# Adding DMAs for half of the squared differences, more placements on VectorE, and a merge table laid anew, in an eight-core audio tower

## The chip, the cores and the metric

The kernel runs on the 8 cores of one Trainium2 chip in one launch. Each core takes 8 of the 64 sequences (80 rows of 512 values) and computes the whole network for them, weights included; the cores exchange nothing. The metric is the device time of the slowest core in microseconds, as the median of several runs. The profile shows one execution on its slowest core (core 0).

## The reference

The reference is a tower of one patch embedding and four pairs of attention and feed-forward block on 512 channels. What the change touches is the second feed-forward block. Its two weight matrices (2048 x 512 and 512 x 2048) are quantised inside the computation: for each block of 64 neighbouring weights sixteen shrunken scales are tried, and the one with the least squared error is kept.

```python
def mse_quant_dequant(w):                       # blocks of 64 along the input, 5 bits, QMAX = 15
    wb = w.reshape(O, I // 64, 64)
    base = jnp.maximum(jnp.max(jnp.abs(wb), -1, keepdims=True), 1e-08) / QMAX
    for s in np.linspace(0.4, 1.0, 16):
        scale = base * s
        deq = jnp.clip(jnp.round(wb / scale), -QMAX, QMAX) * scale
        err = jnp.sum((deq - wb) ** 2, axis=-1, keepdims=True)
        # keep the scale with the least err
    return (jnp.clip(jnp.round(wb / best_scale), -QMAX, QMAX) * best_scale).reshape(O, I)
h = jnp.maximum(x @ quant(w_fc).T, 0.0)
out = (h * h) @ quant(w_proj).T
```

The two weight matrices of the third feed-forward block are quantised to three values in groups of 64 (here: the ternary jobs). The rest of the network is matmuls with weights as they are, norms, rotary embeddings, softmax and a mixture of eight experts.

## The kernel before

Two threads of work run side by side on each engine. The *row thread* (the list `steps`) is the network itself: projections, attention and feed-forward blocks for the core's 80 rows, with weights that SyncE loads into a ring of five slabs of 1 MB. The *quantising thread* (the list `quant`) prepares the weights of the second and third feed-forward block, which the row thread needs late. A step has a part for each engine (`pe`, `act`, `dve`, `pool`), and the two lists are merged for TensorE, ScalarE and VectorE by a table of numbers, `ORDER`: so many slices of the row thread, then so many of the quantising thread, in turns. Each engine works through its merged list strictly in order, and semaphores hold the engines together. GpSimd takes its parts of the quantising thread first.

The quantising thread begins with eight *jobs* of 128x2048 float32 weights (32 groups of 64 in each partition), four for each matrix. A job runs so:

- `Amax` (L1448) takes the greatest magnitude of each group on VectorE, `Magnitudes` (L1476) writes |w| into `v` on ScalarE, `Scaled` (L1496) multiplies `v` by 25 steps over the unit of its group on VectorE. Candidate k has then the step n = 10 + k.
- For each of the 16 candidates, `Place` (L1531) writes the clipped and rounded level of each element as a byte into `r`, on ScalarE as 15 minus the level (L1548), or on VectorE as the level itself (L1557). Which, is set by `DVE_JOBS` and `DVE_PLACES`: two candidates (5 and 11) of the jobs 4 to 7.
- `Differ` (L1559) keeps v - n r in two PSUM halves of 1024 columns on TensorE. It takes the last candidate's term out (L1586) and adds the new one (L1593), four matmuls of 512 columns for each half, with the bytes read as fp8 and scaled identities as weights, which GpSimd writes at the start (`Steps`, L1508).
- `Squared` (L1597) squares each half on ScalarE into a buffer `d` of 128x2048 (L1611), one of four in turns. Where the level was placed as 15 minus itself, the bias of the square puts that right.
- `Sum` (L1614) adds the squares of each group on VectorE (L1630) into `errs`.
- `Choose` (L1632) finds the least of the sixteen sums for each group, `Dequant` (L1659) rounds the weights to the chosen scale on VectorE, and `TurnHalf` (L1680) transposes them on TensorE, copies them back on ScalarE and stores them to HBM, from where the row thread loads them.

`int5_units` (L1915) writes this as a software pipeline over 128 candidates: at its step s candidate s is placed, s - 1 is differed (`DIFFER_AT`), s - 2 squared (`SQUARE_AT`) and s - 3 summed (`SUM_AT`). Squaring a candidate waits until the buffer of four candidates earlier has been summed. A half of PSUM is free for the next candidate when ScalarE has squared it.

Behind the eight jobs come twelve ternary jobs (`ternary_units`), whose weights GpSimd loads with casting DMAs (`NarrowLoad`, L1721). On GpSimd the quantising thread holds, before the change, `Steps`, one wait for the constants and these loads.

Of the kernel before, what the change touches and what calls it, by code (L numbers as in the profile page):

```python
# [24 lines left out]
ALU, ACT, AX = mybir.AluOpType, mybir.ActivationFunctionType, mybir.AxisListType.X  # L25

# [8 lines left out]
GROUP = 64  # L35
JOBW = 2048
JG = JOBW // GROUP
# [16 lines left out]
    ],  # L54
    "act": [
# [14 lines left out]
SHRINKS = np.linspace(0.4, 1.0, 16)  # L70
FIRST_STEP, STEPS_PER_UNIT = 10, 25.0

DVE_JOBS, DVE_PLACES = range(4, 8), (5, 11)

DIFFER_AT, SQUARE_AT, SUM_AT = 1, 2, 3
HALF = JOBW // 2
# [2218 lines left out]
```

## Time and profile before

| | |
|---|---|
| runs, us | 803.78, 803.93, 806.30 (median 803.93) |
| profiled execution | 810.81 us; span of its slowest core 808.8 us |
| spans of the eight cores | 793.5 to 808.8 us |
| mean granted TensorE clock of the cores | 0.942 to 0.950 |
| busy: VectorE, TensorE, ScalarE, GpSimd | 676.6, 665.3, 588.6, 25.8 us |
| HBM read and written | 96.28 and 11.70 MB |

An engine's busy time counts instructions that compute; waiting and issuing DMAs is not in it. Where an instruction starts before the one ahead of it has ended, its row shows its whole duration, and the distance of the starts is what the engine needs for it. A group of instructions is named by the line, the engine and the tiles it writes and reads; `w_int` holds the bytes `r`, `w_ratio` the magnitudes `v`, `w_err` the squares `d`, `half` the PSUM halves.

### The profile page before, as it was taken

The page shows a single profiled execution, that of the slowest core. Times are in us where ns is not written, and L with a number is a line of the kernel's source. Part 1 is how long each engine was busy: PE and PEld are TensorE (multiplying, and loading weights), DVE is VectorE, ACT ScalarE, POOL GpSimd, SP SyncE. Part 2 cuts the span into 40 slices and gives each one's busy share as a digit, 9 for nine tenths or more (in the row PEclk, how much of TensorE's full clock was granted, in tenths as well). Part 3 has the DMA queues.
Part 4 walks back from the last instruction along what each step waited for, and adds up shares of the span by engine and source line. Part 5 has one row for each costly group of instructions (what it writes and reads, how often), then busy time and mean ns, then how long its engine had stood idle before and what let it go on. Part 6 is the DMA issues. An engine that isn't in the chain of part 4 may idle for free.

```text
span 808.8 us, 9175 instructions; the slowest of 8 cores (793.5 to 808.8 us)
## 1 busy us (share of the span) xinstructions
PE 665.3 (82%) x3283; PEld 319.1 (39%) x3283; DVE 676.6 (84%) x925; ACT 588.6 (73%) x622; POOL 25.8 (3%) x46
## 2 busy tenths in 40 slices
PE   4997897986774789899999989677877778987788
PEld 1333442322321434344344444233445656543443
DVE  4699999999999999899979989899746999866242
ACT  4999889998989989999998998893633436310110
POOL 4400000000000000000000000000000100000000
PEclk9999999999999999999999999998996879998699
DMA  6942032440130033155446526106995854487120
GB/s 165 329 179 105 1 121 88 162 150 0 61 140 1 0 96 116 44 192 165 147 147 217 150 75 218 43 2 133 223 213 138 205 113 130 131 284 281 59 78 10
DMA packets 29181, 103.34 MB, mean 128 GB/s; under 512 B 3872, under 2 KB 10832, under 8 KB 23760
## 3 DMA queue, kind: packets, MB, share of 16 engines
q1 hardware_dynamic: 19632, 77.58, 30.1%
q10 hardware_dynamic: 4992, 19.92, 7.3%
q0 software_dynamic: 4512, 5.24, 4.6%
q8 instruction: 27, 0.44, 0.2%
q14 instruction: 18, 0.15, 0.1%
HBM read 96.28 MB, written 11.70 MB: 134 GB/s over the span
## 4 chain that ended last, share of the span: by engine, by line
PE 44%; DVE 30%; ACT 13%; issue 7%; DMA 5%; ACTq 0%; DVEq 0%
DVE errs L1630 11%; PE half L1586 7%; PE bank L1165 7%; PE half L1593 7%; ACT w_err L1611 7%; PE bank L1296 5%; PE bank L1011 3%; PE bank L605 3%; ACT w_int L1548 2%; DMA w_int<-in_n_L_gu 2%; PE half L1165 2%; DMA w_nat<-in_n_L_dn 2%; PE half L1583 2%; DVE compact L825 2%; PE bank L928 1%
## 5 line engine op out<-in xcount | busy, mean ns | idle before, releaser
L1630 DVE TENSOR_REDUCE errs<-w_err 128x32 f32<-128x2048 f32 x128 | 287.5, 2280 | 21.5 <-ACT w_err L1611 20.9
L1611 ACT ACTIVATE w_err<-half 128x1024 f32<-128x1024 f32 x256 | 252.6, 1054 | 26.9 <-PE half L1593 19.7
L1548 ACT ACTIVATE w_int<-w_ratio 128x2048 uint8<-128x2048 f32 x120 | 233.6, 1948 | 3.5 <-DVE w_ratio L1506 3.5
L1586 PE MATMUL half<-w_int,w_err 128*128 128x512 fp8e4 x480 | 148.7, 392 | 50.4 <-ACT w_err L1611 50.0
L1593 PE MATMUL half<-w_int,w_err 128*128 128x512 fp8e4 x512 | 156.6, 389 | 2.3 <-DVE w_int L1557 2.3
L1586 PEld LDWEIGHTS half<-w_int,w_err 128*128 128x128 bf16 x480 | 36.6, 99 | 145.8 <-ACT w_err L1611 116.8
L1593 PEld LDWEIGHTS half<-w_int,w_err 128*128 128x128 bf16 x512 | 51.0, 100 | 72.5 <-issue 15.5
L1165 PE MATMUL bank<-slab,xT 128*80 128x352 f32 (+1 forms) x176 | 64.5, 505 | 1.7 <-ACT xT L563 1.0
L605 PE MATMUL bank<-slab,xT 128*80 128x512 f32 (+4 forms) x128 | 50.5, 526 | 4.6 <-DVE rows L669 3.8
L1296 PE MATMUL bank<-slab,hidT 128*80 128x512 f32 (+1 forms) x86 | 42.1, 610 | 2.3 <-issue 2.3
L1011 PE MATMUL bank<-slab,oT 128*80 128x512 f32 x88 | 41.6, 595 | 2.7 <-ACT oT L935 2.7
L1583 PE MATMUL half<-w_ratio,c_ident 128*128 128x512 f32 x64 | 35.0, 672 | 4.5 <-ACT w_nat L1703 3.1
L1165 PEld LDWEIGHTS bank<-slab,xT 128*80 128x80 f32 x176 | 27.1, 158 | 29.0 <-issue 10.1
L1759 PE MATMUL half<-ident,w_err 128*128 128x128 bf16 x144 | 23.6, 243 | 18.1 <-ACT w_err L1765 13.2
L1765 ACT CAST w_err<-half 128x512 bf16<-128x512 f32 x24 | 14.0, 583 | 20.5 <-PE half L1760 20.5
L605 PEld LDWEIGHTS bank<-slab,xT 128*80 128x80 f32 x128 | 19.0, 159 | 22.9 <-issue 16.5
L1759 PEld LDWEIGHTS half<-ident,w_err 128*128 128x128 bf16 x144 | 15.3, 109 | 27.1 <-issue 21.2
L563 ACT COPY xT<-bank 128x320 f32<-128x320 f32 x9 | 3.9, 433 | 22.7 <-PE bank L554 22.7
L1583 PEld LDWEIGHTS half<-w_ratio,c_ident 128*128 128x128 f32 x64 | 12.3, 211 | 20.1 <-issue 9.2
L1011 PEld LDWEIGHTS bank<-slab,oT 128*80 128x80 f32 x88 | 12.6, 150 | 18.7 <-issue 12.3
L554 PE MATMUL bank<-c_ident,normed_row 80*128 80x80 f32 x36 | 5.3, 281 | 17.7 <-DVE normed_row L523 7.2
L1506 DVE TENSOR_TENSOR w_ratio<-w_ratio,gstat 128x2048 f32<-128x2048 f32 x8 | 18.3, 2286 | 0.7 <-ACT w_ratio L1494 0.7
(281 smaller groups left out, 945.9 us busy)
## 6 DMA issues: line engine op xcount, KB each, us to landing
slab<-in_moe_d SPq DMA_DIRECT2D x8, 768.0 KB, 5.3
slab<-in_moe_g SPq DMA_DIRECT2D x8, 704.0 KB, 5.0
slab<-in_moe_u SPq DMA_DIRECT2D x8, 704.0 KB, 4.9
slab<-in_L0a_wq SPq DMA_DIRECT2D x4, 1024.0 KB, 16.6
slab<-in_L0a_wo SPq DMA_DIRECT2D x4, 1024.0 KB, 6.1
slab<-in_L0f_wq SPq DMA_DIRECT2D x4, 1024.0 KB, 5.9
slab<-in_L0f_wo SPq DMA_DIRECT2D x4, 1024.0 KB, 6.0
L_pr_store<-w_nat ACTq DMA_DIRECT2D x4, 1024.0 KB, 3.9
```

The source lines that it names most:

```text
L605: i = e.matmul(self.bank[0:T, c:c + n], src[0:kn, k, :], w[0:kn, k, :], start=(k == 0), stop=(k == len(kw) - 1))
L1011: i = e.matmul(self.bank[0:T, :], oT[:, self.at + c, :], self.slab.by_depth(D)[:, c, :], start=(self.at + c == 0), stop=(self.last and c = ...
L1165: i = e.matmul(o, x[:, k, :], rhs, start=(k == 0 and x is xs[0]), stop=(k == KC - 1 and x is xs[-1]))
L1296: i = e.matmul(acc_bank.ap[0:T, :], x[0:n, j, :], self.slab.of_depth(j)[0:n], start=(self.first and j == 0 and x is xs[0]), stop=(self.las ...
L1506: e.tensor_tensor(v, v, bc(self.job.stat[:, 2, :], 2, GROUP), ALU.mult).then_inc(q_scaled.sem, 1)
L1548: e.activation(c.r, c.job.v, ACT.Relu, bias=QMAX, scale=-1.0 / c.n).then_inc(q_placed.sem, 1)
L1583: e.matmul(bank, ident[:, :], c.job.v[:, part], start=True, stop=False)
L1586: e.matmul(bank, take, c.before.r[:, part].bitcast(F8), start=False, stop=True, skip_group_check=True)
L1593: i = e.matmul(bank, add, c.r[:, part].bitcast(F8), start=False, stop=True, skip_group_check=c.k > 0)
L1611: e.activation(c.d[:, half * HALF:(half + 1) * HALF], halves[half][:, :], ACT.Square, bias=-c.lacks * c.n).then_inc(q_sq.sem, 1)
L1630: e.tensor_reduce(c.job.errs[:, :, c.k], by_group(c.d), AX, ALU.add).then_inc(q_read.sem, 1)
L1759: e.matmul(self.bank.ap[:, c:c + P], w[:, c:c + P], ident16[:, :], start=True, stop=False)
```

## The change

For the candidates 0, 2, 4, ... 14 of each job a new step `Halve` follows `Squared`: GpSimd waits for both squares and issues a DMA that adds the upper 1024 columns of `d` to the lower 1024, in place. `Sum` then waits for this DMA and reduces only the lower 1024 columns, groups of 32. So that each group has one half in the lower and one in the upper columns, `Magnitudes` writes `v` in that order (first halves of all groups, then second halves), `Scaled` and the unfolded `Sum` follow it with one more dimension; the unfolded `Sum` reduces over two axes. Sums come five candidates behind (`SUM_AT` 5) with the same four buffers. VectorE places the candidates 2, 5, 8, 11 and 14 of all eight jobs. `ORDER` has new numbers.

```diff
+AXY = mybir.AxisListType.XY
 ORDER = {
...
-DVE_JOBS, DVE_PLACES = range(4, 8), (5, 11)
-DIFFER_AT, SQUARE_AT, SUM_AT = 1, 2, 3
+DVE_JOBS, DVE_PLACES = range(0, 8), (2, 5, 8, 11, 14)
+FOLDED = (0, 2, 4, 6, 8, 10, 12, 14)
+DIFFER_AT, SQUARE_AT, SUM_AT = 1, 2, 5
...
+        q_halved = [signal(f"q_halved{i}") for i in range(4)]
...
+        def halved(ap):
+            return ap.rearrange("p (h g j) -> p h g j", h=2, j=GROUP // 2)
+        def in_halves(ap):
+            return ap.rearrange("p (g h j) -> p h g j", h=2, j=GROUP // 2)
...
-                e.activation(self.job.v[:, at:], self.job.w[:, at:], ACT.Abs).then_inc(q_abs.sem, 1)
+                e.activation(halved(self.job.v)[:, :, at // GROUP:], in_halves(self.job.w[:, at:]), ACT.Abs
+                             ).then_inc(q_abs.sem, 1)
...
-                v = by_group(self.job.v)
-                e.tensor_tensor(v, v, bc(self.job.stat[:, 2, :], 2, GROUP), ALU.mult).then_inc(q_scaled.sem, 1)
+                v = halved(self.job.v)
+                e.tensor_tensor(v, v, bc(bc(self.job.stat[:, 2, :], 2, GROUP // 2), 1, 2), ALU.mult).then_inc(q_scaled.sem, 1)
...
+        class Halve(Step):
+            def __init__(self, c):
+                self.c = c
+                self.halved = q_halved[d_bufs.buffers.index(c.d_buf)]
+                c.halved = self.halved.mark(16)
+            def pool(self, e):
+                c = self.c
+                e.wait_ge(*c.squared[1])
+                e.dma_start(c.d[:, 0:HALF], c.d[:, HALF:], accum_op=ALU.add).then_inc(self.halved.sem, 16)
...
+                if c.folded:
+                    e.wait_ge(*c.halved)
+                    e.tensor_reduce(c.job.errs[:, :, c.k], halved(c.d)[:, 0], AX, ALU.add).then_inc(q_read.sem, 1)
+                    return
                 e.wait_ge(*c.squared[1])
-                e.tensor_reduce(c.job.errs[:, :, c.k], by_group(c.d), AX, ALU.add).then_inc(q_read.sem, 1)
+                e.tensor_reduce(c.job.errs[:, :, c.k], halved(c.d).rearrange("p h g j -> p g h j"), AXY, ALU.add
+                                ).then_inc(q_read.sem, 1)
...
                     quant.append(Squared(c))
+                    if c.folded:
+                        quant.append(Halve(c))
```

## Rows read from the trace of the kernel before

**Rows 1.** Page, part 1: busy us (share of the span) and instructions by engine.

```profile
PE 665.3 (82%) x3283; PEld 319.1 (39%) x3283; DVE 676.6 (84%) x925; ACT 588.6 (73%) x622; POOL 25.8 (3%) x46
```

**Rows 2.** Page, part 4: lines with their share of the chain that ended last.

```profile
DVE errs L1630 11%; PE half L1586 7%; PE bank L1165 7%; PE half L1593 7%; ACT w_err L1611 7%; PE bank L1296 5%; PE bank L1011 3%; PE bank L605 3%; ACT w_int L1548 2%; DMA w_int<-in_n_L_gu 2%; PE half L1165 2%; DMA w_nat<-in_n_L_dn 2%; PE half L1583 2%; DVE compact L825 2%; PE bank L928 1%
```

**Rows 3.** Windows: stretch, length, busy PE, PEld, DVE, ACT, POOL; clock, DMA share, GB/s.

```profile
13.00:215.00 202.00, 169.31 (x719) 69.04 (x720) 186.38 (x239) 187.81 (x176) 15.67 (x30) 0.97 0.37 127
13.00:552.00 539.00, 457.74 (x1970) 197.86 (x1970) 500.47 (x571) 505.81 (x489) 15.67 (x30) 0.98 0.34 113
350.00:484.00 134.00, 128.40 (x507) 56.43 (x504) 122.60 (x98) 128.09 (x129) 0.00 (x0) 1.00 0.49 155
552.00:809.00 257.00, 205.59 (x1313) 120.94 (x1311) 170.85 (x349) 79.16 (x130) 7.25 (x10) 0.86 0.58 157
```

**Rows 4.** Timeline of ScalarE, 240 to 285: start, duration, line, tiles, count.

```profile
254.32 2.00 ACT L1611 ACTIVATE w_err<-half 128x1024 f32<-128x1024 f32 x2
256.13 1.99 ACT L1548 ACTIVATE w_int<-w_ratio 128x2048 uint8<-128x2048 f32 x1
257.93 2.02 ACT L1611 ACTIVATE w_err<-half 128x1024 f32<-128x1024 f32 x2
```

**Rows 5.** Timeline of ScalarE around two placements by VectorE; idle before in brackets.

```profile
511.21 1.02 ACT L1611 ACTIVATE w_err<-half 128x1024 f32<-128x1024 f32 x1 [1.23 <-PE half L1593]
512.86 1.02 ACT L1611 ACTIVATE w_err<-half 128x1024 f32<-128x1024 f32 x1 [0.62 <-PE half L1593]
...
527.02 2.01 ACT L1611 ACTIVATE w_err<-half 128x1024 f32<-128x1024 f32 x2
529.31 1.94 ACT L1611 ACTIVATE w_err<-half 128x1024 f32<-128x1024 f32 x2 [0.28 <-PE half L1593]
```

**Rows 6.** Timeline of VectorE, 305 to 330.

```profile
311.61 1.22 DVE L1557 TENSOR_SCALAR w_int<-w_ratio 128x2048 uint8<-128x2048 f32 x1
312.74 6.67 DVE L1630 TENSOR_REDUCE errs<-w_err 128x32 f32<-128x2048 f32 x3
319.32 2.28 DVE L1466 TENSOR_REDUCE gstat<-w_nat 128x32 f32<-128x2048 f32 x1
```

**Rows 7.** Groups (count, busy us, mean ns, idle before) and the one half-size reduction.

```profile
L1630 DVE TENSOR_REDUCE errs<-w_err 128x32 f32<-128x2048 f32 x128 | 287.5, 2280 | 21.5 <-ACT w_err L1611 20.9
L825 DVE TENSOR_REDUCE compact<-masked 80x40 f32<-80x320 f32 x28 | 18.6, 698 | 0.1
L1611 ACT ACTIVATE w_err<-half 128x1024 f32<-128x1024 f32 x256 | 252.6, 1054 | 26.9 <-PE half L1593 19.7 <-DVE errs L1630 3.9 <-ACT w_nat L1703 2.8
...
7.25 1.22 DVE L1462 TENSOR_REDUCE gstat<-w_nat 128x16 f32<-128x1024 f32 x1 [6.39 <-DMA w_nat<-in_n_L_pr]
```

**Rows 8.** DMA queues (packets, MB, share) and issues (KB, us to landing).

```profile
q1 hardware_dynamic: 19632, 77.58, 30.1%
q0 software_dynamic: 4512, 5.24, 4.6%
slab<-in_L0a_wq SPq DMA_DIRECT2D x4, 1024.0 KB, 16.6
L_pr_store<-w_nat ACTq DMA_DIRECT2D x4, 1024.0 KB, 3.9
w_err<-in_n_L_dn POOLq DMA_DIRECT2D x2, 512.0 KB, 13.1
```

**Rows 9.** Timelines of GpSimd, VectorE, ScalarE at the start; GpSimd's DMA issues.

```profile
11.32 2.43 POOL L1518 TENSOR_SCALAR w_err<-c_ident 128x128 bf16<-128x128 f32 x1
29.26 0.53 POOL L1519 TENSOR_SCALAR w_err<-c_ident 128x128 bf16<-128x128 f32 x1
...
11.07 2.29 DVE L1506 TENSOR_TENSOR w_ratio<-w_ratio,gstat 128x2048 f32<-128x2048 f32 x1
...
20.51 1.02 ACT L1611 ACTIVATE w_err<-half 128x1024 f32<-128x1024 f32 x1 [1.40 <-PE half L1593]
...
L1721 POOL DMA_DIRECT2D w_err<-in_n_L_gu x6: 740/740/747, 596.2 to 673.1; - x6
```

More of the change, by code:

```diff
@@ L1491, in act @@
                     e.wait_ge(*self.job.half_in)
-                    e.activation(self.job.v[:, 0:at], self.job.w[:, 0:at], ACT.Abs)
+                    e.activation(halved(self.job.v)[:, :, 0:JG // 2], in_halves(self.job.w[:, 0:at]), ACT.Abs)
                 e.wait_ge(*self.job.arrived)
-                e.activation(self.job.v[:, at:], self.job.w[:, at:], ACT.Abs).then_inc(q_abs.sem, 1)
+                e.activation(halved(self.job.v)[:, :, at // GROUP:], in_halves(self.job.w[:, at:]), ACT.Abs
+                             ).then_inc(q_abs.sem, 1)
         class Scaled(Step):
@@ L1528, in __init__ @@
                 self.by_dve = job.number in DVE_JOBS and k in DVE_PLACES
+                self.folded = k in FOLDED
                 self.lacks = 0.0 if self.by_dve else QMAX
```

36 rows, old and new, of the table ORDER are left out of this document.

## The prediction

> **What bounds the kernel now.** I read the page's busy shares first [rows 1]: VectorE, TensorE and ScalarE are each busy for 73 to 84% of the span, so no single engine explains it, and a stage has to be looked at. The chain of waits [rows 2] names the lines: Sum (L1630), Differ (L1586, L1593), Squared (L1611) and Place (L1548) head it. All of them belong to the search over the 128 candidates. Then I cut the span where that search begins (13 us) and where its last job is chosen (552 us) and read the windows [rows 3]. In these 539 us ScalarE is busy for 505.8 us, VectorE for 500.5 and TensorE for 457.7: 93.8%, 92.9% and 85%. In the 257 us behind it ScalarE has only 79 us of work. So the search stage is held by two engines at once, with the third close (95.8% in the stretch 350 to 484), and an edit has to relieve both of the first two to count. This one does. The tail is TensorE, DMA and waits, and no edit touches an instruction of it.
>
> **ScalarE.** Of 128 placements it keeps 88 instead of 120: VectorE places 5 of 16 in eight jobs (40) where it placed 2 of 16 in four (8). In an undisturbed stretch the next instruction starts 1.80 us after a Place and 1.81 after the pair of squares [rows 4], less than the durations shown, because neighbours overlap. 32 x 1.80 = 57.6 us go. Something comes back: where VectorE places, two pairs of squares follow each other with no Place between, and TensorE has only the second square's time to write the half anew. The row for that is 527.02, after which the next pair starts at 529.31 instead of 528.83: 0.47 us more than the pitch [rows 5]. 32 x 0.47 = 15 us. The other end is the place of 511.21, where TensorE came late as well and ScalarE stood idle for 1.23 and 0.62 us [rows 5]; I take the first, since there ScalarE and TensorE were ready, and keep 1.85 us for a rival. ScalarE: 505.8 - 57.6 + 15 = 463 us. The new output order of Magnitudes moves the same elements eight times; I cost it at nothing (a whole extra pass would be 8 x 1.8 = 14 us).
>
> **VectorE.** Three Sums and the start of the next instruction lie 6.58 us apart: 2.19 each; a Place takes 1.13 to the next start [rows 6]. A reduction over 1024 elements exists once, Amax on the first half load: 1.22 us [rows 7], and with the same overlap of 0.09 us 1.13. So a folded Sum saves 1.06 us: 64 x 1.06 = 67.8 us go, 32 x 1.13 = 36.2 us come, net -31.6: 500.5 - 31.6 = 469 us. The 64 unfolded Sums now read each group in two runs of 32. The bounds: nothing, as L1630 at 2280 ns for 2048 elements [rows 7]; or the rate of L825, which reads with a step of ten elements and takes 698 ns for 320, some 2.1 ns for each element against 1.1. I take nothing, as the runs stay adjacent inside, and keep the other end for a rival. Scaled has the same elements and two broadcasts: nothing.
>
> **TensorE** does the same matmuls: 458 us. The new table moves row work: adding up its runs, when the halves of the first job are turned 68 slices of the row thread stand before it on TensorE (116 before), 48 on VectorE (82), and at the last job's turn 397 (398), 254 (248) and, on ScalarE, 244 (238). The first two jobs are thinned out and later ones thickened; what is left for the tail is the same.
>
> **The folds.** 64 DMAs from GpSimd's queue read 2 x 512 KB and write 512 KB each. No row shows an accumulating DMA. Time on the 16 engines, from both sides: queue q1 moved 77.58 MB in 30.1% of the span, 3.1 us a MB, so 1.6 us for the written 512 KB alone; queue q0 had 4.6% for ten casting loads (1 MB read, 512 KB written), 3.7 us each [rows 8]. I take 3.7, the row with the same read and write: 237 us, beside 0.34 x 539 = 183 us of weights [rows 3], some 82% of a stage of 510 us. Below nothing it can't go, as all transfers of before stay. To landing: 3.9 us (a 1 MB store that goes out alone) up to 13.1 (loads of GpSimd's queue among others) and 16.6 (weights queued at the start) [rows 8]; I take 6 to 8. What is late if it is more: Sum waits for the fold, behind it on VectorE every later Sum, Place and row step, and Squared of four candidates on waits for that Sum, with Differ on TensorE behind it. At 510 / 128 = 4.0 us a candidate, three candidates lie between Squared and Sum, so about 11 us of landing are hidden. Of GpSimd's queue: the issues stand behind Steps, whose last instruction starts at 29.26, while the first square is ready at 21.5 [rows 9], and ScalarE needs that buffer again four candidates of 3.6 us later [rows 4], at about 35; 29.8 + 7 + 1.2 is 38: some 3 us once. The last fold adds about 2 us at the end of the stage. SP's queue is not touched.
>
> A row shows that GpSimd and VectorE can hold each other up: the instruction that began at 11.32 took 2.43 us instead of 0.53, while VectorE's 128x2048 tensor_tensor ran from 11.07 to 13.36 [rows 9]. Place runs at twice the Sum's rate for the same 2048 elements (1.22 against 2.28 us [rows 6, 7]). The Trainium skill (SBUF — State Buffer, "Who interferes with whom") says that a tensor_scalar in a two-port mode takes the port pair that VectorE shares with GpSimd for the whole instruction, and that a DMA issued from GpSimd can't write its descriptors meanwhile; it speaks against placing more on VectorE beside folds, though by it tensor_reduce never contends. By that rule a fold is late by at most one Place, 1.2 us, inside the 11 us: the sum stays. The other way round GpSimd holds VectorE up, which is a rival.
>
> On the transfer: the skill (Collectives: The Full Stack, "The bandwidth ceiling") says that an adding DMA costs its two source reads, at about 31 GB/s an engine; an estimate by that page is 64 KB / 31 GB/s = 2.1 us a fold and 135 us in all, which would leave the engines emptier than my 237.
>
> **The sum.** VectorE 469, ScalarE 463, TensorE 458. The largest, with the idle share that it has now (7.1%): 469 / 0.929 = 505, so -34. Plus 3 and 2 from the folds: -29. Against the profiled execution (span 808.8, time 810.81) that is 782; the cores' spans go from 793.5 to 808.8, and the median of the runs is 803.93, so the forecast is 803.9 - 29 = 775 us. Its own range: three engines within 2.5% of each other wait for each other more (at 10% idle, 521: -18 and -13 with the folds' 5), and with the idle time of the busy stretch, 4.2% on TensorE, it would be 490 (-49 + 5 = -44): 760 to 791.
>
> **The rivals.**
> - *The gain is eaten between the engines.* Each VectorE placement costs ScalarE 1.85 us as at 511.21: 32 x 1.38 = 44 us more, 507 / 0.938 = 541, so +2: 806. Or GpSimd holds VectorE up for each of 40 Places by an issue (740 ns [rows 9]): 30 us, 499 / 0.929 = 537, -2. For it: TensorE at 95.8% in 350 to 484. Against: in the whole stage Squared waits 19.7 us for TensorE [rows 7], the eight present placements of VectorE included.
> - *Folds land late (slower).* From 11 us of landing on, four buffers don't do: each us more delays 32 rounds of four candidates, 32 us. At 13.1 us it is 67 - 34 = +33: 837. It decides from 12 us on. For it: the 13.1 and 16.6 of [rows 8]. Against: those landings lie where several MB were queued at once; over the stage the DMA engines are busy for 0.34 of the time, 0.37 in its first 202 us [rows 3].
> - *The two-run Sum goes at L825's rate (slower).* 64 x 2.1 = 134 us on VectorE: (469 + 134) / 0.929 = 649, +110: 914.
> - *More than forecast.* The stage packs as in 350 to 484 and the tail, which runs 14 more row slices beside the ternary jobs on TensorE, gives some us too: 755.
>
> **How the numbers follow.** Forecast 0.60, more 0.13, eaten 0.11, late folds 0.13, two-run Sum 0.03. About 0.3% (2.4 us) is what a measurement of this kernel can tell from no change. The eaten case divides into faster 0.03, same 0.05, slower 0.03; so faster 0.76, same 0.05, slower 0.19. The range takes in the forecast, most of "more" and the eaten case: 757 to 808.
>
> **What would show it.** Sum in two forms, 64 at about 1.2 us and 64 at 2.28; 40 Places on VectorE at 1.22; ScalarE's Place x88; the last Sum at about 520 instead of 552; an idle share on VectorE of 7 to 10% in the stage; folds landing in 6 to 8 us, with waits of Sum for the fold of few us in all. I am wrong if Sum waits for the fold in most rounds, if Squared waits for TensorE by over 1 us a placement, or if the tail grows from 257 us by what the stage lost.

## The result and the profile after

The changed kernel takes 826.0 us (median of four runs, 825.2 to 834.2), the kernel before 805.1 beside it: a ratio of 1.0266 [1.0183, 1.0349]. Slower by about 21 us where 775 was forecast; it lies above the range of 757 to 808. The profiled execution took 825.23 us, with a span of 823.4. In some executions the cores of one die, or of both, run at a lower granted clock and take longer: this ratio and those below leave such executions out, and where only two others are left, their two times are given instead.

First rows of the changed kernel: busy time by engine, the groups of the search (count, busy us, mean ns, idle before and what ended it), the folds' transfers (KB, us to landing) and the queue that they use. A fold is the DMA of `Halve`. The rows answer to [rows 1, 7, 8].

```profile
PE 676.2 (82%) x3283; PEld 324.9 (39%) x3283; DVE 644.2 (78%) x957; ACT 538.3 (65%) x590; POOL 84.3 (10%) x110
L1627 ACT ACTIVATE w_err<-half 128x1024 f32<-128x1024 f32 x256 | 250.2, 1029 | 72.2 <-PE half L1609 30.7 <-DVE errs L1663 21.6 <-DVE errs L1660 16.1
L1564 ACT ACTIVATE w_int<-w_ratio 128x2048 uint8<-128x2048 f32 x88 | 168.8, 1920 | 6.0 <-DVE w_ratio L1521 6.0
L1663 DVE TENSOR_REDUCE errs<-w_err 128x32 f32<-128x2048 f32 x64 | 145.7, 2277 | 0.1
L1660 DVE TENSOR_REDUCE errs<-w_err 128x32 f32<-128x1024 f32 x64 | 77.8, 1215 | 58.9 <-DMA w_err<-w_err 58.4
L1641 POOL DMA_DIRECT2D w_err<-w_err x64 | 57.3, 900 | 480.1 <-ACT w_err L1627 474.2
L1573 DVE TENSOR_SCALAR w_int<-w_ratio 128x2048 uint8<-128x2048 f32 x40 | 48.7, 1218 | 2.0 <-PE half L1609 2.0
w_err<-w_err POOLq DMA_DIRECT2D x64, 512.0 KB, 5.0
q0 software_dynamic: 13728, 38.80, 25.8%
```

The prices of VectorE's and ScalarE's instructions are as forecast: 64 Sums of 1.215 us (L1660) and 64 of 2.277 (L1663), 40 placements of 1.218 on VectorE (L1573), 88 left on ScalarE (L1564). ScalarE and VectorE are busy for 50 and 32 us less than in [rows 1]. And yet the span grew by 14.6 us. What grew stands in the last column: Squared (L1627) was preceded by 72.2 us of idle time (26.9 before, [rows 7]), and the folded Sum by 58.4 us of waiting for its fold. Of the 72.2 us, 30.7 are waits for TensorE (19.7 before) and 37.7 waits for a buffer that VectorE had not summed yet (21.6 behind the unfolded and 16.1 behind the folded Sum; 3.9 before).

Windows of the slowest core, cut at the end of each job's choice (the reciprocal in Choose), show where. They hold what ran in the time of a job, the row thread's work too. Columns: stretch, length, busy us of PE, PEld, DVE, ACT and POOL (instructions in brackets), granted clock, DMA share, GB/s. First the kernel before:

```profile
13.00:97.77 84.77, 75.59 (x338) 31.62 (x339) 72.86 (x96) 78.61 (x76) 15.67 (x30) 0.98 0.49 165
97.77:162.99 65.22, 57.69 (x254) 24.82 (x252) 63.17 (x78) 60.70 (x58) 0.00 (x0) 1.00 0.33 120
162.99:233.77 70.78, 51.52 (x192) 19.52 (x191) 68.40 (x94) 65.08 (x60) 0.00 (x0) 0.95 0.22 81
233.77:299.37 65.60, 44.62 (x204) 18.83 (x203) 62.86 (x71) 62.70 (x59) 0.00 (x0) 0.95 0.09 33
299.37:364.22 64.85, 60.29 (x253) 28.22 (x252) 60.84 (x67) 60.44 (x61) 0.00 (x0) 0.97 0.38 123
364.22:426.31 62.09, 60.43 (x235) 26.00 (x235) 55.68 (x41) 59.60 (x58) 0.00 (x0) 1.00 0.51 159
426.31:496.57 70.26, 65.50 (x262) 29.31 (x261) 64.52 (x77) 66.14 (x69) 0.00 (x0) 1.00 0.48 149
496.57:555.63 59.06, 43.98 (x245) 19.97 (x243) 55.56 (x56) 52.94 (x55) 1.27 (x2) 0.97 0.22 71
```

The same of the changed kernel:

```profile
13.00:94.71 81.71, 68.42 (x231) 26.09 (x231) 57.28 (x62) 64.54 (x58) 26.19 (x39) 0.98 0.83 228
94.71:160.60 65.89, 47.65 (x259) 20.18 (x257) 62.98 (x79) 57.86 (x59) 7.61 (x9) 0.92 0.42 96
160.60:226.33 65.73, 59.62 (x255) 25.09 (x254) 59.19 (x78) 53.79 (x54) 6.09 (x7) 0.95 0.63 160
226.33:315.65 89.32, 68.07 (x270) 28.64 (x269) 79.61 (x139) 64.66 (x67) 7.74 (x9) 0.89 0.52 141
315.65:373.83 58.18, 52.90 (x225) 23.84 (x224) 55.22 (x69) 48.82 (x49) 6.20 (x7) 1.00 0.64 168
373.83:441.85 68.02, 61.98 (x242) 27.72 (x241) 49.97 (x42) 57.97 (x60) 7.87 (x9) 0.97 0.74 202
441.85:512.61 70.76, 63.31 (x239) 27.41 (x238) 53.20 (x55) 54.64 (x58) 7.70 (x8) 0.95 0.75 203
512.61:580.31 67.70, 54.95 (x290) 25.61 (x288) 60.90 (x102) 54.23 (x63) 7.14 (x9) 1.00 0.58 147
```

The stage (13 us to the last choice) grew from 542.6 to 567.3 us, +24.7; what lies behind it shrank from 253.2 to 243.1, -10.1. Two readings:
- The fourth job went from 65.6 to 89.3 us. VectorE issues 139 instructions in it where it issued 71, and is busy for 79.6 us of it: the new table puts the row work of several projections beside this one search. The sixth and seventh job have 42 and 55 (41 and 77 before).
- Before, the fullest engine changes from job to job: ScalarE in the first and seventh, VectorE in the second to fifth and the last, TensorE in the sixth (60.4 of 62.1). Adding up the fullest engine of each job gives 78.61 + 63.17 + 68.40 + 62.86 + 60.84 + 60.43 + 66.14 + 55.56 = 516.0 us before and 68.42 + 62.98 + 59.62 + 79.61 + 55.22 + 61.98 + 63.31 + 60.90 = 512.0 after. Over the whole stage the fullest engine falls from 506.2 to 478.4, 28 us where the forecast had 37. By job only 4 us go.

### The profile page after: what moved, and what is told of

Read it like the earlier page. It is cut to its first block, busy times and chain, and to the rows that moved or that the text cites. A ratio compares the mean times of both kernels' runs of the same rounds, so it can differ in the third digit from the quotient of the medians.

```text
span 823.4 us, 9241 instructions; the slowest of 8 cores (794.8 to 823.4 us)
## 1 busy us (share of the span) xinstructions
PE 676.2 (82%) x3283; PEld 324.9 (39%) x3283; DVE 644.2 (78%) x957; ACT 538.3 (65%) x590; POOL 84.3 (10%) x110
## 3 DMA queue, kind: packets, MB, share of 16 engines
q0 software_dynamic: 13728, 38.80, 25.8%
## 4 chain that ended last, share of the span: by engine, by line
PE 41%; DVE 24%; ACT 13%; DMA 11%; issue 8%; POOL 2%; SPq 0%; ACTq 0%; DVEq 0%
DMA w_err<-w_err 7%; ACT w_err L1627 7%; PE half L1602 6%; PE half L1609 6%; PE bank L1017 5%; PE bank L611 5%; PE bank L1171 4%; DVE errs L1663 4%; PE bank L1302 4%; ACT w_int L1564 2%; PE half L1171 2%; DMA w_err<-in_n_L_gu 2%; DVE w_int L1706 2%; PE bank L934 2%; DVE w_int L1573 1%
## 5 line engine op out<-in xcount | busy, mean ns | idle before, releaser
L1627 ACT ACTIVATE w_err<-half 128x1024 f32<-128x1024 f32 x256 | 250.2, 1029 | 72.2 <-PE half L1609 30.7
L1602 PE MATMUL half<-w_int,w_err 128*128 128x512 fp8e4 x480 | 152.1, 400 | 52.7 <-ACT w_err L1627 52.3
L1564 ACT ACTIVATE w_int<-w_ratio 128x2048 uint8<-128x2048 f32 x88 | 168.8, 1920 | 6.0 <-DVE w_ratio L1521 6.0
L1609 PE MATMUL half<-w_int,w_err 128*128 128x512 fp8e4 x512 | 159.8, 395 | 1.9 <-DVE w_int L1573 1.9
L1663 DVE TENSOR_REDUCE errs<-w_err 128x32 f32<-128x2048 f32 x64 | 145.7, 2277 | 0.1
L1660 DVE TENSOR_REDUCE errs<-w_err 128x32 f32<-128x1024 f32 x64 | 77.8, 1215 | 58.9 <-DMA w_err<-w_err 58.4
L1641 POOL DMA_DIRECT2D w_err<-w_err x64 | 57.3, 900 | 480.1 <-ACT w_err L1627 474.2
L611 PE MATMUL bank<-slab,xT 128*80 128x512 f32 (+4 forms) x128 | 54.8, 563 | 7.4 <-DVE rows L675 6.4
L1573 DVE TENSOR_SCALAR w_int<-w_ratio 128x2048 uint8<-128x2048 f32 x40 | 48.7, 1218 | 2.0 <-PE half L1609 2.0
L1017 PE MATMUL bank<-slab,oT 128*80 128x512 f32 x88 | 44.3, 620 | 3.1 <-ACT oT L941 3.1
L1799 ACT CAST w_err<-half 128x512 bf16<-128x512 f32 x24 | 14.0, 585 | 21.6 <-PE half L1794 21.6
L1732 PE MATMUL half<-c_ident,w_nat 128*128 128x128 f32 x128 | 17.4, 293 | 10.4 <-DVE w_nat L1711 8.3
L1732 PEld LDWEIGHTS half<-c_ident,w_nat 128*128 128x128 f32 x128 | 15.5, 151 | 14.2 <-DVE w_nat L1711 8.4
## 6 DMA issues: line engine op xcount, KB each, us to landing
w_err<-w_err POOLq DMA_DIRECT2D x64, 512.0 KB, 5.0
```

The source lines that it names most:

```text
L611: i = e.matmul(self.bank[0:T, c:c + n], src[0:kn, k, :], w[0:kn, k, :], start=(k == 0), stop=(k == len(kw) - 1))
L1017: i = e.matmul(self.bank[0:T, :], oT[:, self.at + c, :], self.slab.by_depth(D)[:, c, :], start=(self.at + c == 0), stop=(self.last and c = ...
L1564: e.activation(c.r, c.job.v, ACT.Relu, bias=QMAX, scale=-1.0 / c.n).then_inc(q_placed.sem, 1)
L1573: e.tensor_scalar(c.r, c.job.v, 1.0 / c.n, QMAX, ALU.mult, ALU.min).then_inc(q_placed_dve.sem, 1)
L1602: e.matmul(bank, take, c.before.r[:, part].bitcast(F8), start=False, stop=True, skip_group_check=True)
L1609: i = e.matmul(bank, add, c.r[:, part].bitcast(F8), start=False, stop=True, skip_group_check=c.k > 0)
```

## The experiments

Each time stands beside runs of the kernel before on the same chip, whose medians were 805 to 807 us; ratios are to those. Some runs leave out a part of the squares, so that their sums are not the whole computation; the text says which.

**Parts of the change under either table.** Carried over means: the old table's order, with the new steps put at the places that answer to them.

e1, all edits, the old table carried over:
```
-ORDER = {...}   # laid anew
+ORDER = {...}   # of the kernel before, carried over
```


> All edits of the change, but the merge table is the one of before carried over: each step of the quantising thread stands behind as many slices of the row thread as it did before, a fold right behind its squares, and a Sum that comes two candidates later behind what is there. Theory 1 (the new table is at fault: on all eight cores the fourth job takes 84 to 91 us instead of 65, where four row projections with their head norms stand close together from 249 to 284 us and the search waits behind them; the edits themselves save): 775 to 790 us, ratio to before 0.965 to 0.98. Theory 2 (the folds cost it: their landing, GpSimd, the traffic): not under before, 805 to 826 us. Theory 3 (VectorE's 40 placements cost it, by handing over to TensorE late): also not under before.


856.3 us, 1.064 [1.0601, 1.0679]. Theories 1 and 2 had less than this. With the edits, the new table is 30 us better than the old one; it alone is not at fault.

e2, no folds (the upper half of the even candidates' squares is left out of their sums):
```
 def pool(self, e):
-    e.wait_ge(*c.squared[1])
-    e.dma_start(c.d[:, 0:HALF], c.d[:, HALF:], accum_op=ALU.add)...
+    return
...
-    e.wait_ge(*c.halved)
+    e.wait_ge(*c.squared[1])
```


> The changed kernel with its new table, without the folding DMAs: a folded Sum waits for the squares alone and reduces the lower 1024 columns (so half of the squares of these candidates are left out). Theory 2: the loss goes with the DMAs, 780 us or less, 0.97 of before. Theory 1: only the wait at the start (VectorE idle for 20 us before its first Sum, some 12 us later than before) goes, and a few us of later waits; 808 to 816 us, still over before. Theory 3: 826 us as the changed kernel.


803.3 us, 0.997 [0.9942, 0.9998], in none of the three ranges. The folds cost 23 us. But without any fold, with the light Sums and the light ScalarE, the kernel is hardly faster than before: the forecast's gain is missing here too. Here Squared waits for TensorE nearly as long as in the changed kernel, and for buffers that are not summed yet 16.2 us:

```profile
L1627 ACT ACTIVATE w_err<-half 128x1024 f32<-128x1024 f32 x256 | 250.1, 1030 | 48.4 <-PE half L1609 28.6 <-DVE errs L1662 9.3 <-DVE errs L1659 6.9
```

e3, the kernel before with 40 placements on VectorE, and e4, the changed kernel with the old table carried over and the old 8 placements:
```
-DVE_JOBS, DVE_PLACES = range(4, 8), (5, 11)
+DVE_JOBS, DVE_PLACES = range(0, 8), (2, 5, 8, 11, 14)    # e3; the reverse in e4
```


> The kernel before with its own table, and the 40 placements on VectorE alone; no folds, Sum three candidates behind. VectorE, with 500 us busy in the stage, gets 36 us more and nothing goes: by the sum of the prediction 537 us of work, so 815 to 831 us, ratio 1.01 to 1.035 (theories 1 and 2). Theory 3: more than that, over 840 us, since the hand-over to TensorE costs on top.

> Folds, the late Sums and the table of before carried over, with the placements of before (ScalarE keeps 120 of 128). VectorE sheds 68 us, ScalarE nothing and stays at 506 us of work. Theories 1 and 3: little moves, 793 to 805 us (0.985 to 1.0), since ScalarE holds the stage. Theory 2: slower than before, 815 us or more.


843.8 us, 1.0484 [1.0445, 1.0522], and 852.0 us, 1.0567 [1.0514, 1.0619]. Each part alone, under the old table, costs more than the whole change. In e3 the waits are on the new hand-over; columns: engine, line, releaser, us in total, times, longest, from 13 to 560 us:

```profile
ACT w_err L1611 <- PE half L1593: 72.6, 53, 8.0
PEld half L1593 <- DVE w_int L1557: 48.3, 13, 7.1
PE half L1593 <- DVE w_int L1557: 42.2, 11, 6.6
```

TensorE stands for up to 7 us at a placement that waits in VectorE's queue, and Squared for up to 8 behind it. In the changed kernel TensorE's matmuls waited 1.9 us in all for L1573, and 25.8 us for such placements in e6 (shorter Sums, old table): under the new order they are done in time.

e5, half Sums for the even candidates in the kernel before (the upper half of their squares is left out of the sum), and e6, the same with 40 placements on VectorE:
```
+if c.k % 2 == 0:
+    half = c.d[:, 0:HALF].rearrange("p (g i) -> p g i", i=GROUP // 2)
+    e.tensor_reduce(c.job.errs[:, :, c.k], half, AX, ALU.add)...
+    return
```


> The kernel before, with its own table and placements, but the Sums of the even candidates reduce only the lower 1024 columns (half of their squares is left out), with no fold: VectorE sheds 68 us of the stage for nothing. Work theory (the stage follows its busiest engine): ScalarE keeps 506 us, so at most 8 us less, 797 to 807 us. Order theory (the stage is held by what waits in line on each engine, bursts of the row thread ahead of the search's steps included): the shorter Sums let VectorE reach the bursts sooner, so a gain of some 10 to 20 us, 785 to 797.

> The same shortened Sums and the 40 placements on VectorE, with the table of before: all the work that the change moves, with a fold that costs nothing, in the old order. Work theory: VectorE 469 and ScalarE 463 us, so 770 to 780 us, 0.955 to 0.97 of before. Order theory: VectorE's placements stand in line behind its bursts of row work, and TensorE waits for them as in the run with the placements alone (43 us there); 800 to 830 us, no gain.


797.9 us, 0.9889 [0.9848, 0.9931], and 822.0 us, 1.0152 [1.0104, 1.0201]. 68 us less of Sum on VectorE give 9; the placements on top of it cost 24. e5 lies where the work theory had it, e6 where the order theory had it.

**The fold by itself.** e7: all 64 folds are issued, but add the lower half to the upper one, and the folded Sum (which reads the lower half alone, so half of the squares are left out) does not wait for them; the buffer's next writer does.
```
-e.dma_start(c.d[:, 0:HALF], c.d[:, HALF:], accum_op=ALU.add)
+e.dma_start(c.d[:, HALF:], c.d[:, 0:HALF], accum_op=ALU.add)
...
-e.wait_ge(*c.halved)            # Sum
+e.wait_ge(*c.squared[1])
```


> The changed kernel with all 64 folding DMAs, each adding the lower half to the upper instead, so that Sum reduces the lower half without waiting (half of the squares is left out); only the next use of the buffer waits for the DMA, four candidates on. If the landing of the folds costs the 23 us between the changed kernel and the one without folds: 800 to 806 us. If the traffic, GpSimd's issues or the shared ports cost it: 820 to 827 us.


806.4 us, 0.9985 [0.9966, 1.0003]. Transfers, issues and ports together cost at most some 5 us against e2 (1.0003 - 0.9942 of 806 us, the far ends of the two intervals; 1 us between the ratios), one wait of Squared for the first fold (7.9 us) included. That Sum waits for the landing costs the rest: 20 us by the medians, 23 by the ratios.

e8, the first three candidates of the first job that would be folded stay unfolded:
```
-self.folded = k in FOLDED
+self.folded = k in FOLDED and (job.number > 0 or k >= 6)
```


> The changed kernel, where the candidates 0, 2 and 4 of the first job are not folded: GpSimd is still writing its identities then. If the start (VectorE idle 20 us, ScalarE 7.6 us before the first fold lands) carries on to the end: 812 to 818 us. If later waits swallow it, as the row thread has its own pace: 823 to 827 us.


819.0 us, 1.015 [1.0126, 1.0174], 1 us above the range for a start that carries on: 7 of the 20 us are the start.

Where the other waits come from is read in the changed kernel's timeline: GpSimd's issues and the folded Sums that waited for them.

```profile
32.20 1.96 POOL L1641 DMA_DIRECT2D w_err<-w_err  x2
41.24 1.22 DVE L1660 TENSOR_REDUCE errs<-w_err 128x32 f32<-128x1024 f32 x1 [20.21 <-DMA w_err<-w_err]
42.49 1.94 ACT L1627 ACTIVATE w_err<-half 128x1024 f32<-128x1024 f32 x2 [7.57 <-DVE errs L1660]
...
439.34 0.86 POOL L1641 DMA_DIRECT2D w_err<-w_err  x1 [11.00 <-ACT w_err L1627]
441.85 0.35 DVE L1690 RECIPROCAL gstat<-gstat 128x32 f32<-128x32 f32 x1
451.54 1.22 DVE L1660 TENSOR_REDUCE errs<-w_err 128x32 f32<-128x1024 f32 x1 [9.34 <-DMA w_err<-w_err]
```

The first fold was issued at 32.20 (behind Steps, as forecast) and landed 9.0 us later; ScalarE stood still for 7.57 us with its buffers full. At 439.34 the seventh job's first fold is issued, 2.5 us before VectorE comes to the end of the sixth job's choice and turns to that fold's Sum: it stands for 9.34 us, and the Sum starts 12.2 after the issue. With each of the 64 issues set in order against its Sum, VectorE reached the Sum between 2.7 and 29.4 us after the issue (once before it, at the start), with a median of 8.8; the folds took 4.5 to 12.5 us to land. 18 of 64 Sums waited, all of them reached within 8.0 us of the issue. The sixth and seventh job hold 16.0 and 14.6 us of such waits (the rows of those jobs added up), and they are 9.4 and 6.7 us longer than in e2.

**Another order.** e9, e10 and e11 are the changed kernel, the kernel before and e2 with nothing but the merge table replaced: the same steps in an order of my own, in 750 to 783 runs on TensorE, 535 to 581 on ScalarE and 523 to 601 on VectorE (291, 163 and 139 in the change's).


> The changed kernel with nothing but its merge table laid anew: the same steps on the same engines in another order (783, 561 and 601 runs in the three lists, finer than the 291, 163 and 139 of the change). Order theory (the lists are what keeps the work taken off from showing: each engine waits for the head of its list while work that could run stands behind it): 780 to 805, at least 20 us under the changed kernel's 826, and the idle time of ScalarE before Squared at most half of its 72 us. Loop theory (the chain of one candidate through Place, Differ, Squared, fold and Sum sets the pace, in whatever order): 815 to 835. If the wait for the folds alone is the loss and can't be hidden by any order, it stays above the 803 of the kernel without folds.

> The kernel before with nothing but its merge table laid anew in the same way: the control for the re-laid changed kernel. If the edits are worth what the sum said once the order fits (34 us of stage), this one is 20 to 35 us slower than the re-laid changed kernel: 800 to 810, as it is now. If the order alone is what gains and the edits add nothing, it is no slower than that one: 775 to 795, with the two within 8 us of each other.

> The changed kernel without the fold's transfers (so half of the squares are left out of the even candidates' sums, as in the run without folds), with its merge table laid anew. It has the lighter work of the sum (ScalarE 463, VectorE 469 us) and no fold to wait for. Work theory: with an order that fits, 765 to 785, that is the 775 forecast. Loop theory: 795 to 805 as before the new order (803).


836.6 us, 1.0373 [1.035, 1.0396]; 833.8 and 836.8 us; 824.3 us, 1.0221 [1.0197, 1.0245]. My order is 11, about 29 and 21 us worse than those that it replaced, and neither theory's range was met. In e9 the waits for folds shrank to 23.4 us, and the whole was slower all the same: Squared waited for TensorE for 57.8 us (30.7 in the changed kernel), and the fourth job is 85.4 us long there too. These runs say that the order is worth tens of microseconds either way, and not what the best one would be.

**The placements under the new table.** e12, e13 and e14: the changed kernel with 8 placements on VectorE, e2 with 8, the changed kernel with 16.
```
-DVE_JOBS, DVE_PLACES = range(0, 8), (2, 5, 8, 11, 14)
+DVE_JOBS, DVE_PLACES = range(4, 8), (5, 11)     # e12, e13
+DVE_JOBS, DVE_PLACES = range(0, 8), (5, 11)     # e14
```


> The changed kernel with the folds and its own merge table, but VectorE places as few as before: candidates 5 and 11 in the last four jobs, 8 in all instead of 40, the other 32 back on ScalarE (+32 x 1.92 = 61 us there, -32 x 1.22 = 39 us on VectorE). Convoy theory (a placement in VectorE's list ties ScalarE and TensorE to VectorE's row bursts and fold waits, so moving work that way costs more waiting than it frees): 795 to 815, at least 10 us under the changed kernel's 826. Rival, the sum of the work (ScalarE is the fullest engine again, 506 + 15 us): 830 to 850, slower than the changed kernel. Rival, the new table is laid for 40 placements and only fits them: also above 826.

> As the run without folds (the even candidates' sums read half of the squares, no transfer; 803), but with 8 placements on VectorE instead of 40, in the same new table. Convoy theory: 780 to 795, under that run, and beside the 798 that half sums alone gave under the old table. Work theory: ScalarE's list is 61 us longer and sets the pace, 805 to 825.

> The changed kernel with 16 placements on VectorE instead of 40 (candidates 5 and 11 in all eight jobs), its folds and table kept: a dose between the two. Convoy theory: between the run with 8 and the changed kernel, 800 to 820. Work theory: 826 to 840.


840.3 us, 1.0436 [1.036, 1.0512]; 832.4, 1.0286 [1.0219, 1.0353]; 839.2, 1.0403 [1.0336, 1.0471]. My convoy theory falls: with this table, fewer placements on VectorE are slower. e12 and e14 lie in the ranges of the rivals, e13 above both of its own. With e2, e5 and e6 there is a square of four, all with half Sums and no folds. Its rows differ in more than the table: under the old one the Sums come three candidates behind and `v` lies as before, under the new one five behind and in halves.

| | 8 placements on VectorE | 40 |
|---|---|---|
| old table | 797.9 (e5) | 822.0 (e6) |
| new table | 832.4 (e13) | 803.3 (e2) |

Each table with its Sums fits the placement that it was laid for, and the other placement costs 24 to 29 us. For e13 the rival is not set apart: ScalarE has 50 us more to do there. On the diagonal the move of 32 placements is worth nothing, though ScalarE's busy time in the stage falls by 50 us.

**Does any engine's work set the pace?** On e2: e15 halves the odd candidates' Sums too, e16 cuts the second half bank's squares to 256 of 1024 columns from the second job on, e17 does both, e18 also cuts TensorE's matmuls there to these 256 columns.
```
 e.tensor_reduce(errs, halved(c.d)[:, 0], AX, ALU.add)                  # e15, e17, e18: odd Sums too
...
+n = 256 if half and c.job.number else HALF                             # e16 to e18: Squared
...
+if half and c.job.number:                                              # e18: Differ
+    parts, banks_ = [slice(HALF, HALF + 256)], [halves[half][:, 0:256]]
```


> The run without folds (803), in which the odd candidates' sums too read only half of the squares: 64 Sums fall from 2.28 to 1.22 us, 68 us less on VectorE, nothing else changed. If VectorE's work still sets the pace of the stage, 745 to 770. If no engine's work does (the order of TensorE's list, with the rows in it, and the wait of each half bank do), 795 to 805.

> The run without folds (803), in which the squares of the second half bank cover 256 of 1024 columns from the second job on (the rest of the squares is left as it was): an estimated 0.6 us less for each of 112 activations, some 70 us less on ScalarE. If ScalarE's work sets the pace, 745 to 770. If no engine's work does, 795 to 805. The half bank also comes free earlier, so a gain here and none with the light VectorE speaks for the loop TensorE to ScalarE and back.

> Both of the above at once: VectorE some 400 and ScalarE some 390 us of work in the stage, against 458 of TensorE. If the two bound it together (each hides the other's gain), well under both others, 720 to 750. If TensorE's list with its rows is the bound, 790 to 805.

> The run with both engines light (778), and TensorE lighter too: from the second job on the matmuls of the second half bank cover the 256 columns that the squares there read, one matmul of 256 columns for two of 512 (the rest is left out). That is some 14 us of TensorE's 304 us of these matmuls less in each of seven jobs. Fullest-engine-by-job theory (each job lasts as long as its own fullest engine; in the sixth and seventh job of the run with both light that is TensorE, 55.6 of 56.4 and 64.3 of 64.8 us): these two fall to 45 to 55 us each, the fourth, where VectorE has 71 of 79 us, falls by less than 5, and the whole run is 735 to 755. List theory (the order's waits set the pace, whatever an engine has to do): 765 to 780, with the sixth and seventh job as they are.


793.8 us, 0.9857 [0.9799, 0.9915]; 796.6, 0.9886 [0.9831, 0.9942]; 777.8, 0.9652 [0.9585, 0.9719]; 763.1, 0.9455 [0.9395, 0.9515]. Against e2, some 70 us less work on one engine give 9 or 7 us, and 140 us on both give 25; e17 lies between its two ranges. In e16 half of what ScalarE no longer does comes back as waits of Squared: 84.4 us where e2 has 48.4, of which 50.2 for TensorE and 28.3 for buffers not yet summed. The windows of the fourth, sixth and seventh job say why; first e2, then e17, then e18:

```profile
219.48:303.85 84.37, 64.78 (x270) 27.86 (x269) 79.51 (x140) 64.55 (x67) 0.00 (x0) 0.92 0.25 92
361.91:420.51 58.60, 57.33 (x232) 25.76 (x229) 49.79 (x43) 55.15 (x57) 0.00 (x0) 1.00 0.48 160
420.51:484.62 64.11, 62.52 (x247) 27.24 (x246) 53.04 (x55) 56.76 (x59) 0.00 (x0) 1.00 0.50 157
```

```profile
208.38:287.00 78.62, 63.24 (x268) 28.00 (x266) 71.16 (x139) 54.05 (x67) 0.00 (x0) 0.93 0.30 99
341.28:397.69 56.41, 55.60 (x230) 26.31 (x228) 41.46 (x42) 44.77 (x57) 0.00 (x0) 1.00 0.53 164
397.69:462.50 64.81, 64.27 (x256) 30.01 (x257) 44.88 (x55) 47.95 (x60) 0.00 (x0) 1.00 0.53 165
```

```profile
204.01:283.39 79.38, 54.17 (x222) 24.47 (x221) 71.15 (x139) 52.81 (x66) 0.00 (x0) 0.85 0.30 102
335.71:386.76 51.05, 47.61 (x199) 21.69 (x197) 41.25 (x43) 44.50 (x57) 0.00 (x0) 1.00 0.55 179
386.76:444.66 57.90, 53.53 (x221) 24.48 (x221) 44.69 (x54) 46.87 (x60) 0.00 (x0) 1.00 0.58 183
```

In the sixth and seventh job of e2 TensorE is busy for 98% of the time. Taking 8 us each off VectorE and 9 to 10 off ScalarE leaves these jobs at 56 and 65 us (59 and 64 in e2), and only a lighter TensorE (8 and 11 us less) shortens them, by 5 and 7 us. In the fourth, where VectorE has 79.5 of 84.4 us, it is the other way round: 8 us less on VectorE and 10 on ScalarE shorten it by 6, and 9 us less on TensorE not at all. e18 as a whole fell between its two ranges: the direction by job is as the theory had it, the size is half.

The sums of each job's fullest engine beside the stage (from the same windows of each kernel's slowest core, us):

| kernel | fullest by job | stage | remainder | median |
|---|---|---|---|---|
| before | 516.0 | 542.6 | 26.6 | 805 |
| e5 (half Sums, old table) | 507.1 | 537.8 | 30.7 | 797.9 |
| e2 (no folds) | 503.1 | 540.3 | 37.2 | 803.3 |
| e7 (folds not waited for) | 503.8 | 548.7 | 44.9 | 806.4 |
| after | 512.0 | 567.3 | 55.3 | 826.0 |
| e6, e13 (table and placement crossed) | 505.1, 512.7 | 559.3, 566.0 | 54.2, 53.3 | 822.0, 832.4 |
| e9 (another order) | 514.8 | 572.9 | 58.1 | 836.6 |
| e15, e16 | 481.5, 501.3 | 530.0, 532.6 | 48.5, 31.3 | 793.8, 796.6 |
| e17 | 477.1 | 515.7 | 38.7 | 777.8 |
| e18 | 440.9 | 497.0 | 56.1 | 763.1 |

From before to e2 the sum falls by 13 us, not by 37; from e2 to e17 it falls by 26 and the stage by 25. That is not a price for every run: from e2 to e15 the sum falls by 22 and the stage by 10, to e16 by 2 and 8, from e17 to e18 by 36 and 19. The remainder (what the stage lasts beyond the sum) is not given by it: it is 27 to 37 us where table and placement fit and there are no folds, 45 with folds that no Sum waits for, 53 to 58 in the changed kernel, e6, e13 and e9, and 31 to 56 in e15 to e18. No run with the whole computation in it beats the kernel before.

## Why the prediction was wrong, step by step

**The prices: right.** 1.13 us to the next start and 1.22 shown for a folded Sum were forecast and 1.215 is shown; the Sum in two runs of 32 stayed at 2.277, so that rival falls. In the stage ScalarE's busy time fell by 50 us where 57.6 was counted and VectorE's by 26 where 31.6 was. The hand-over was put at 0.47 us for each added placement, 15 us in all; Squared waits for TensorE for 30.7 us after and 19.7 before [rows 7], +11.

**The sum: the step that failed first.** Of the 51 us between forecast and result some 33 lie here (e2 has 803.3 where -34 alone would be 770) and 18 in the folds (23 for 5). "The largest, with the idle share that it has now (7.1%): 469 / 0.929 = 505, so -34." It took one maximum over 539 us of [rows 3]. That the largest of three sums falls by 37 says nothing where the largest differs from stretch to stretch. The prediction had the row for it: in 350 to 484 TensorE is busy for 128.4 of 134 us [rows 3], and there little that is taken off the others can show. By job the fullest engine's sum falls from 516.0 to 503.1 in e2, and the stage at the share of before (516.0 of 542.6) would be 529: -14 where -34 stood; measured is -2. The share of 7.1% did not stay either: VectorE is idle for 15.7% of the changed kernel's stage (478.4 of 567.3 busy). e15 to e18 show on the chip that no one engine's work over the whole stage sets the time: 68 us of VectorE's and some 70 of ScalarE's bought 9 and 7, and 49 of TensorE's, with both others light, 15.

**The table: costed at nothing.** I counted the row slices ahead of the first job and at the last job's turn, and took what lay between as thinned here and thickened there. In between it puts 139 of VectorE's instructions into the fourth job, where the kernel before had 71. In every kernel with this table the fourth job takes 79 to 91 us, and its neighbours 52 to 66. But the crowd is not what keeps the sum by job so high: under the old table, without it, the same placements and half Sums give 505.1 (e6), and 503.1 under the new one (e2). Not shown: that a table without this crowd would be faster, since those that I laid for the changed kernel and e2 had it too and were slower.

**The later Sums: put at nothing.** With Sums five candidates behind and the same four buffers, the Sum that frees a buffer stands one step of the pipeline ahead of the square that needs it, and not three as before. The prediction counted what this gives the fold to land, and no cost of what it takes from ScalarE. Squared waits 37.7 us for such Sums after and 16.2 in e2, where the kernel before has 3.9 and e5 and e6, with Sums three behind, have 1.7 and 6. No run changes this distance alone, so its cost is not shown; in e9, under another table, these waits are 4.5 us and the kernel is slower.

**The folds: the mechanism right, the cover and the start mis-sized.** Time on the engines: q0 took 25.8% of 823.4 us, of which 4.6% of 808.8 was there before [rows 8], so (212.4 - 37.2) / 64 = 2.7 us a fold where I took 3.7. An estimate by the Trainium skill (Collectives: The Full Stack, "The bandwidth ceiling") was 2.1; the run lies between the two. Landing: a median of 5.0 us, and up to 12.5, where I took 6 to 8. The cover was the error: "about 11 us of landing are hidden" took three candidates at an even pace, and VectorE reached the Sum anywhere from 2.7 to 29.4 us after the issue. With 11 us for each fold, the same landings would have left under 3 us of waits. Waits of "3 and 2" us became 58.4 on VectorE, and 20 to 23 us of the run (e2, e7). Of the start, 3 us were forecast and 7 measured (e8): GpSimd got there at 32.20 and not 29.8, and the first fold took 9.0 and not 7. That is the rival "folds land late" in kind, but not by its price: it wanted every fold to land after 12 us, and here 18 of 64 were reached before theirs had landed. None of the three signs under "I am wrong if" came: 18 of 64 rounds are not most, Squared's waits for TensorE are 0.8 us for each of 40 placements, and the tail shrank.

**Ports and GpSimd: right.** The rule that was weighed (the Trainium skill, SBUF — State Buffer, "Who interferes with whom") makes a fold late by one Place at most; the trace agrees, as of five issues that overlapped a placement two lasted 1.70 us instead of 0.86, until 0.1 us after the placement's end. The 40 placements took 1.218 us with folds and 1.217 in e2 without, GpSimd's issues 0.90 us on average against the 0.74 of [rows 9], and e7 leaves at most 5 us for all of it.

**The tail.** "what is left for the tail is the same": it fell from 253.2 to 243.1 us, in e2 to 244.2. VectorE has 326 instructions there instead of 343 and TensorE 1284 matmuls instead of 1308. This hid a part of the loss.

**The account.** From before to e2 the stage changes by -2: -13 by the fullest engines and +11 of remainder. From e2 to after, with the folds, it grows by 27: +18 of remainder and +9 by the fullest engines, half of it on TensorE in the sixth job (57.3 us at a granted clock of 1.00, 62.0 at 0.97, with ten more matmuls in its window). With -10 in the tail that is +14.6 in the span of the profiled execution; the medians say +21. What stays open is the 11 us of remainder between before and e2: table, placements and later Sums changed together there, and no run takes them apart.

## What to carry to other kernels

Where several engines share a stage and each follows its list strictly, cut the stage at its own rhythm (here, jobs) and add up the fullest engine of each piece; the fullest engine of the whole stage fell by 28 us here, by job only 4 to 13 went, and without folds the stage shrank by 2. The sum by job shows where work taken off can't count; it is not yet a forecast of the time. When a schedule is laid anew, count from the table how much of each engine's other work stands beside each piece, not only at both ends. A transfer put between producer and consumer is hidden only as far as its own consumer is away, and not by the mean distance: a median distance of 8.8 us over a median landing of 5.0 left 58 us of waits. And where a consumer is set later with as many buffers as before, ask what that leaves to the buffers' next writer.

## What the runs showed of the hardware

The granted clock was lower in the run whose TensorE had less to do. In e18, whose matmuls are fewer, it was 0.74 in the second job (88 to 145 us) where e17 had 0.94, and TensorE was busy for 43.1 us with 228 matmuls and 45.1 with 257; its mean over the cores fell from about 0.94 to 0.90. Not everywhere: in the sixth and seventh job, with 8 and 11 us less on TensorE, it stayed at 1.00. In the changed kernel's crowded fourth job it was 0.89 against 0.95 before. The two levels are visible in single rows there:

```profile
255.34 0.69 DVE L675 TENSOR_TENSOR rows<-bank,vecs 80x512 f32<-80x512 f32 x1
256.18 1.97 PE L611 MATMUL bank<-slab,xT 128*80 128x512 f32 x2 [4.03 <-DVE rows L675]
257.94 1.06 PE L1602 MATMUL half<-w_int,w_err 128*128 128x512 fp8e4 x2
```

At 257.94, after TensorE had stood for 4.03 us behind a row of VectorE's, two matmuls of Differ take 1.06 us; at 251.55 two of the same size took 0.59. The granted clock is 1.00 from 244 to 251 us and 0.50 from 256 to 259 (the levels of 2.4 and 1.2 GHz), and at 264.35 two such matmuls take 0.60 again. This row burst on VectorE cost TensorE the wait and a slow stretch behind it.
